# Rounding the feed-forward weights to -1, 0, 1 on GpSimd alone, without ScalarE's Sign

**Profile.** One profiled execution on the slowest core, in us unless ns is written; L12 is line 12 of the kernel. 1 busy time (PEld: TensorE's weight loads), 2 busy tenths in 40 slices (PEclk: granted clock), 3 DMA queues, 4 the chain that ended last, 5 costly groups with the idle time before them and its releaser, 6 DMA issues.

```text
span 736.6 us, 16947 instructions
## 1 busy us (share of the span) xinstructions
PE 708.0 (96%) x6690; PEld 546.4 (74%) x6690; DVE 365.5 (50%) x1084; ACT 327.2 (44%) x641; POOL 121.7 (17%) x192
## 2 busy tenths in 40 slices
PE   7999999999599999999999999999998999999987
PEld 7787887887478878777787887777776667766743
DVE  5624324324043242252342333158577978897786
ACT  4424465465244545444454443455225424433434
POOL 1141010010211011011010000001223242233120
PEclk9999999999889999999999999999999999999999
DMA  7225243252122313413111110625001022112101
GB/s 262 85 65 173 94 135 135 90 177 92 36 85 89 111 42 89 121 32 96 57 33 55 40 46 23 221 67 205 39 1 29 8 51 49 24 27 50 44 1 44
DMA packets 49359, 57.51 MB, mean 78 GB/s; under 512 B 17808, under 2 KB 38544, under 8 KB 48048
## 3 DMA queue, kind: packets, MB, share of 16 engines
q1 hardware_dynamic: 45328, 40.19, 17.9%
q0 software_dynamic: 3328, 16.78, 6.7%
q10 hardware_dynamic: 672, 0.13, 0.1%
HBM read 51.12 MB, written 2.16 MB: 72 GB/s over the span
## 4 chain that ended last, share of the span: by engine, by line
PE 86%; DVE 6%; issue 4%; ACT 2%; DMA 2%; POOL 1%; SPq 0%; DVEq 0%; ACTq 0%; POOLq 0%
PE bank L239 65%; PE bank L487 4%; PE bank L659 3%; PE bank L501 3%; PE bank L478 3%; PE bank L698 2%; PE bank L619 1%; PE bank L418 1%; DMA stage<-in_w_xo 1%; PE bank L606 1%; PE bank L594 1%; DVE s_sb L1493 1%; DVE h_max L1500 1%; DVE h_sb L1477 1%; PE bank L401 0%
## 5 line engine op out<-in xcount | busy, mean ns | idle before, releaser
L1331 DVE TENSOR_TENSOR o_sb<-last_part,bank 128x128 f32<-128x128 f32 x32 | 9.2, 288 | 207.2 <-PE bank L501 207.2
L239 PE MATMUL bank<-wv_high,ctx_high 128*128 128x512 f32 x256 | 103.8, 405 | 0.0
L239 PE MATMUL bank<-ctx_high,wk_high 128*128 128x512 f32 x256 | 102.7, 401 | 0.0
L239 PE MATMUL bank<-wv_high,ctx_low 128*128 128x512 f32 x256 | 100.6, 393 | 0.0
L239 PE MATMUL bank<-wv_low,ctx_high 128*128 128x512 f32 x256 | 100.4, 392 | 0.0
L239 PE MATMUL bank<-ctx_high,wk_low 128*128 128x512 f32 x256 | 99.9, 390 | 0.0
L239 PE MATMUL bank<-ctx_low,wk_high 128*128 128x512 f32 x256 | 99.7, 390 | 0.0
L854 ACT ACTIVATE probs<-probs,nmax 128x257 f32<-128x257 f32 x128 | 63.7, 500 | 44.8 <-DVE nmax L1311 44.8
L860 ACT ACTIVATE vals<-bank 128x512 f32<-128x512 f32 x64 | 38.2, 598 | 95.9 <-PE bank L239 95.9
L849 ACT ACTIVATE kT<-bank,bxk 128x512 f32<-128x512 f32 x64 | 43.9, 690 | 73.6 <-PE bank L239 73.6
L239 PEld LDWEIGHTS bank<-wv_high,ctx_high 128*128 128x128 f32 x256 | 48.6, 190 | 16.0 <-issue 7.0
(11 more groups left out here) (221 smaller groups left out, 1323.8 us busy)
## 6 DMA issues: line engine op xcount, KB each, us to landing
raw<-in_ctx_t SPq DMA_DIRECT2D x32, 512.0 KB, 4.0
stage<-in_w POOLq DMA_DIRECT2D x16, 1024.0 KB, 6.0
X<-in_x SPq DMA_DIRECT2D x4, 512.0 KB, 4.3
v_last<-last_values SPq DMA_DIRECT2D x32, 64.0 KB
out<-X SPq DMA_DIRECT2D x8, 256.0 KB, 2.4
stage<-in_w_xv SPq DMA_DIRECT2D x1, 1024.0 KB, 8.5
stage<-in_w_xq SPq DMA_DIRECT2D x1, 1024.0 KB, 10.9
stage<-in_w_xk SPq DMA_DIRECT2D x1, 1024.0 KB, 5.5
```

The lines of the kernel that those rows point to most:

```text
L239: last = pe.matmul(to, left(i, c), right(j, c), start=(c == 0 and i + j == 0), stop=(c == C - 1 and i == 1))
```

**Old kernel.**

- time, three runs: 738.51, 738.81, 736.34 us (median 738.51)
- the profiled execution: 738.51 us, span 736.6 us
- granted TensorE clock, mean: 0.993
- TensorE matmul (PE) busy: 708.0 us (96%)
- VectorE (DVE) busy: 365.5 us (50%)
- ScalarE (ACT) busy: 327.2 us (44%)
- GpSimd (POOL) busy: 121.7 us (17%)
- chain that ended last: PE 86%, DVE 6%, issue 4%, ACT 2%, DMA 2%, POOL 1%

**Task.**

```python
x = x + xattn(layernorm(x), ctx, ctx, mask, ...)   # 16 heads of 32, 257 keys per sequence
x = x + retention(layernorm(x), ...)
x = x + ffn(layernorm(x), W1, b1, W2, b2)          # 512 -> 2048 -> 512

def bitlinear(x, W, b):
    w_scale = clip(mean(abs(W)), EPS, None)
    Wq = clip(round(W / w_scale), -1.0, 1.0) * w_scale
    x_scale = clip(max(abs(x), axis=-1, keepdims=True), EPS, None)
    xq = clip(round(x * (QB / x_scale)), -QB - 1.0, QB) * (x_scale / QB)
    return einsum('bnd,hd->bnh', xq, Wq) + b
```

**Modification.** GpSimd now makes all three passes over a chunk: multiply and add the rounding constant, subtract it and limit to at most 1, limit to at least -1 with the bf16 weight tile as output. Between the second and the third it picks the queries of the pair's second sequence, as it did between its pass and the wait for the Sign. ScalarE's Sign is gone, with its bias vector, its semaphore and the two loops that held it; pairs 5 to 14 are one plain loop. SyncE, which waited for eight Signs ahead of the load of the output weight, waits for the 24th step of GpSimd.

```diff
@@ sync
             sp.wait_ge(last_weighed, B - 2)
             load_last(B - 1, 1)
-            sp.wait_ge(ffn_signed, 8)
+            sp.wait_ge(ffn_step, 24)
             load_weight(3)
@@ scalar
-            def sign_chunk(m, k, to):
-
-                act.wait_ge(ffn_step, m + 1)
-                act.activation(to, stage[k][:, :, :].rearrange("p c n -> p (c n)"), ACT.Sign,
-                               bias=unrounding[:, :]).then_inc(ffn_signed, 1)
...
             sequences(0)
             with act.Fori(1, C + 1) as i:
                 sequences(i, lambda: sum_magnitudes(2 * i - 2, 0), lambda: sum_magnitudes(2 * i - 1, 1))
-            with act.Fori(0, C // 2) as j:
-                for k in range(2):
-                    sequences(2 * j + (C + 1 + k), lambda: sign_up(2 * j + k, k))
-            with act.Fori(C // 2, C) as j:
-                for k in range(2):
-                    sequences(2 * j + (C + 1 + k), lambda: sign_down(2 * j + k, k))
-            with act.Fori(3 * C + 1, PAIRS - 1) as i:
+            with act.Fori(C + 1, PAIRS - 1) as i:
                 sequences(i)
@@ gpsimd
-            pool.memset(unrounding[:, :], -ROUND).then_inc(exponents_set, 1)
-            pool.wait_ge(exponents_set, 6)
+            pool.wait_ge(exponents_set, 5)
...
                 at = flat[n % 2]
+                to = w1q[:, m, :] if m < C else w2q[:, 4 * (m - C):4 * (m - C + 1), :].rearrange("p f d -> p (f d)")
                 pool.tensor_scalar(at, at, w_inv[:, m // C:m // C + 1], ROUND, ALU.mult, ALU.add).then_inc(ffn_step, 1)
+                pool.wait_ge(ffn_step, 3 * m + 1)
+                pool.tensor_scalar(at, at, ROUND, 1.0, ALU.subtract, ALU.min).then_inc(ffn_step, 1)
+                pool.wait_ge(ffn_step, 3 * m + 2)
                 between()
-                pool.wait_ge(ffn_signed, m + 1)
+                pool.tensor_scalar(to, at, -1.0, None, ALU.max).then_inc(ffn_step, 1)
+                pool.wait_ge(ffn_step, 3 * m + 3)
                 if n + 2 < 16:
                     load_chunk(n + 2)
```

More of the change, by code:

```diff
@@ L99, in build_block @@
         last_quant = vec("last_quant", [4])
-        h_max, rounding, unrounding = vec("h_max", [4]), vec("rounding", [1]), vec("unrounding", [1])
+        h_max, rounding = vec("h_max", [4]), vec("rounding", [1])
         lastT = vec("lastT", [C, B])
@@ L193, in build_block @@
         ffn_summed, ffn_step, ffn_scaled = sem("ffn_summed"), sem("ffn_step"), sem("ffn_scaled")
-        ffn_signed = sem("ffn_signed")
         o_high, o_low, o_projected, o_added = sem("o_high"), sem("o_low"), sem("o_projected"), sem("o_added")
```

**Predicted.** TensorE was taken to set the pace through the sixteen pairs, with only the first Sign costing time. Removing its 11.2 us loss, less a remaining 2.85 us wait, gains 8.35 us: predicted 730.2 us, range 728.0 to 733.5.

**Effect.** Run time went up by 3.3%.

The changed kernel takes 763.07 us (median of 4 runs, 759.92 to 764.97); the kernel before took 738.66 us beside it (4 runs). The ratio is 1.0334, 95% interval 1.0293 to 1.0375: 24.4 us slower. The forecast was 730.2 us.

What follows compares the result with a forecast made beforehand.

Steps and rivals of the forecast that it cites:

- TensorE's one stall of 8.4 us at 193.6 us: First pair with rounding: TensorE idles until 202.0 us because ScalarE's key copy follows the Sign; pair loses 11.2 us.
- about 2.85 us for the picked queries: Same pair after the change: TensorE still waits from 193.6 to about 196.45 us for GpSimd's pick of the queries.
- 8.35: Whole kernel: predicted gain in us, 11.2 lost in the first rounding pair minus 2.85 of remaining wait.
- three passes at about 2.0 us each: GpSimd, each weight chunk: three passes of about 2.0 us replace one, with some 10 us to spare at the later pick.
- a term that the forecast's sum put at nothing: VectorE beside GpSimd's added passes: no slowdown counted in the sum, which was only 11.2 - 2.85 us.
- the way to the other side: Eight pairs: added passes slow VectorE's score masking, transposes wait, over 1 us lost each, about 741 us; slower: 0.03.
- an idle time of 2.85 us ends before the clock falls: First rounding pair: TensorE's clock falls some 4.4 us into idle time, so a 2.85 us wait should leave it whole.
- its other case, 733 us: First rounding pair: TensorE's clock falls all the same, so the gain is only 5.5 us; no separate chance given.

**Why the prediction was wrong.**

**What the forecast had right.** It said that TensorE's one stall of 8.4 us at 193.6 us came from ScalarE standing at the first Sign, that this wait would go, and that about 2.85 us for the picked queries would remain. Measured: no ScalarE wait there, 3.3 us for the queries. With the Sign gone and GpSimd's work kept to one 2 us pass (weights scaled, not rounded), the kernel took 732.4 us, a gain of 6 us on 738.4, where the forecast had 8.35.

**The step that failed: three passes at about 2.0 us each.** The forecast priced the added passes by the one pass that was in the profile, since tile and engine were the same. That pass is a multiply then an add. The subtract then min took 7.1 us and the max 5.4 to 5.9 us, so a chunk cost about 14.7 us of GpSimd, not 6. The operations decided: with both added passes turned into a multiply and add (the two limits left out) they took 2.4 and 2.0 us, and the kernel 733.1 us. Constant or per-partition scalar made no such difference, and multiply alone took 5.4 us too. Why these operations are slow, no run shows. What the longer passes did to VectorE was a term that the forecast's sum put at nothing.

For the same thing there is a rule of thumb in the Trainium skill, "GPSIMD Engine Reference", section 4.1, Engine selection: an elementwise operation with one input runs at roughly line rate there. The multiply-add and the copy agree with it (1.9 to 2.0 us for 2,048 elements a partition), the max and the subtract at 5.4 us do not; the measurement decides.

**The main cause: GpSimd's long second pass holds VectorE, and VectorE holds TensorE.** This is what made the kernel slower. VectorE's copy of the raw context to the high part, 0.69 us by itself, took 7.57 us where it began 0.07 us behind the 7.09 us pass, and was over 0.55 us after the pass. VectorE's release of the bank for TensorE's mix stands behind that copy. The slack there is about 5 us (a hold of 5.86 us made TensorE wait 0.89 us, one of 7.57 us made it wait 2.63 us). These waits sum to 20.2 us in seven places. Around the six longest TensorE's clock fell to half speed for a few microseconds: its busy time is 718.0 us, against 707.0 us with one short pass per chunk. 20.2 + 11.0 = 31.2 us is close to the 29.5 us by which the spans of those two profiled executions differ (761.7 and 732.2 us; the medians differ by 30.6). Cutting only the two slow passes into four instructions of 512 columns each, with the same values computed and more GpSimd time in all, brought 731.3 us; that isolates the length of one instruction as the cause. Cutting only the second pass brought 732.5 us. Cutting only the third brought 753.6 us: the third adds 9.5 us when the second is whole. One way is seen in the trace: it held a small product of VectorE's for 3.5 us and so made the next context's load late, and TensorE's longest wait, 6.7 us, followed. How the rest of the 9.5 us comes about stays open.

The forecast did name VectorE being slowed as the way to the other side, but took the masking of the scores for the victim and gave it 3 chances in 100. The masking reads PSUM and stayed at 422 ns in both kernels. The Trainium skill, "SBUF — State Buffer", section "Who interferes with whom", states the rule: GpSimd and VectorE share a port pair as an exclusive lock; whoever issues first has it for the whole instruction, against a VectorE copy or cast in a two-port mode or, where GpSimd reads SBUF, an operation with two SBUF inputs, while other VectorE instructions are not touched. The trace agrees on who is touched: the cast went from 0.69 to 7.57 us, a product of two SBUF tiles from 0.28 to 3.5 us, the masks did not change. Which of the two issued first the trace does not show, but it does show that either can be the one to wait: where cast and subtract-and-min pass started in the same hundredth of a microsecond, the cast once took 7.64 us, and once 0.70 us with the pass at 7.65 in place of 7.09. It does not agree on the whole instruction for the products: the 3.5 us one was over 1.6 us before the pass that held it, and the measurement decides.

**The clock.** The forecast had it that an idle time of 2.85 us ends before the clock falls. That step failed too. The wait for the picked queries lasted 2.8 to 3.6 us in the seven kernels without the Sign; the clock fell to 0.50 in it or soon after it in six of them, and stayed at 1.00 only in the one with the second pass alone cut (3.0 us). The forecast had named this as its other case, 733 us, and the kernels without a long second pass measured 731.3 to 733.1 (medians). The clock differs between executions as well: with one pass per chunk the kernel took 730.6 us at a mean granted clock of 0.999 and 734.0 us at 0.995. It also fell around the 2.6 us waits behind VectorE: in one place it was whole through the wait and at 0.50 more than 1 us after work had begun, in another it fell at the end of the wait.

**What to carry to other kernels.**

An engine with 17% busy time is not free: price an added instruction by a row with the same operations, not only the same size and engine, and on GpSimd look for multiply-then-add or copy. Where VectorE casts, or combines two SBUF tiles, beside GpSimd, compare the longest GpSimd instruction with the slack behind VectorE, and cut the instruction if it is longer. Short instructions right behind one another can add up: a cast took 2.83 us behind two picks of 0.2 and 0.3 us and a pass of 1.97 us. Here, quarters cost GpSimd 14 us more and saved 32 us of kernel time.

**What had not been expected of the hardware.**

- GpSimd's tensor-scalar on 128x2048 float32: multiply+add 1.9 to 2.0 us, or up to 2.9 us beside VectorE, copy 1.9 us; multiply, subtract, min or max alone 5.4 us (up to 6.3 us beside VectorE); add+min, subtract+add, subtract+min, max+min 7.1 us. For subtract+min, 128x512 took 2.0 us on average: four of them 8.1 us against 7.1.
- Who is held was not foretold by the starts in the trace. Casts that started 0.06 to 0.12 us after a whole subtract+min or subtract pass took 5.9 to 7.6 us; beside multiply+add passes, and beside two passes with a per-partition scalar and min, casts that started 0.04 to 0.07 us after the pass took 0.7 us. Started in the same hundredth as the same pass, one cast took 7.64 us and another 0.70 us.
- A held cast ended about 0.55 us after the pass that held it; held products of two SBUF tiles ended up to 1.6 us before it.
- TensorE's clock can fall after a wait of only 2.6 us, and then also when it is already at work again.
